# Where a bias is added, which engine adds x to the projection, how many gather buffers there are, and two rows of an expert layer in the gather phase

### What does this kernel compute?

```python
# two residual blocks around layer norms without scale
x = x + _layernorm(attn(_layernorm(x)))
x = x + _layernorm(ffn(_layernorm(x)))

# attn(u): xz = u @ W_in.T; xs, z = halves; xc = silu(conv4(xs) + conv_b)
#          dt = (xc @ W_x.T)[..., :32]; a = softplus(dt @ W_dt.T + b_dt)
#          return (xc * a * silu(z)) @ W_out.T + u
# ffn(u):  logits = u @ W_router; e = argmax(logits)            (4 experts)
#          h = gelu(u @ W1[e] + b1[e])                          (1024 -> 4096)
#          y = h @ Wo + bo + u                                  (4096 -> 1024)
#          return layer_norm(y, ln_gamma, ln_beta)
```

### What was edited?

- `lb_tok` (`ln2 + bo`) is gone, with its 16 VectorE additions and 16 stores. The accumulators `Y` of the output layer are filled from `ln2_tok` in bf16, and VectorE adds `bo` there (`dve_bias`), once for each of the 16 tiles.
- `x2` was a ScalarE step (scale and bias out of PSUM into `n`) and a GpSimd addition. Now VectorE computes `x + scale * projection` out of PSUM in one step per half tile. The norm's constant shift of each token isn't added: it is stored as column 1024 of `x2_tok` and added with the residual at the end. The second norm doesn't see a constant shift.
- There are 16 gather buffers in place of 8.
- Rows 0 and 1 of the first expert layer run in the gather phase, from four weight tiles `wa` of their own; the first `wc` row is `g = 4`.
- The rank step of VectorE is moved in the loop, and that of the last tile is interleaved with the tables.

```diff
+                if 4 <= it < NT:
+                    dve_ranks(v, it - 4, after)
...
-                    v.wait_ge(S["x2_pl"], i + 1)
+                    v.wait_ge(X[sl], 16 * (col // 5 + 1))
+                    v.wait_ge(S["rs2_pl"], i + 1)
+                    for half in range(2):
+                        xh = xt[sl][:, 512 * half:512 * (half + 1)]
+                        ins = v.scalar_tensor_tensor(xh, PS[2 * (i % 2) + half][:], rs[:, col:col + 1], xh,
+                                                     ALU.mult, ALU.add)
+                    ins.then_inc(S["t_ve"], 1)
...
-                if it >= 3 and it < NT:
-                    dve_lb(v, it - 3)
...
-            dve_tables(v, after)
-            for i in range(NT - 3, NT):
-                dve_lb(v, i)
+            dve_tables(v, after, chained)
...
-                    for half in range(2):
-                        ins = s.activation(nb[i % 2][:, 512 * half:512 * (half + 1)], PS[2 * (i % 2) + half][:],
-                                           AF.Identity, scale=rs[:, col:col + 1], bias=nm[:, col:col + 1])
-                    ins.then_inc(S["n_act"], 1)
...
-                    g.tensor_tensor(xt[sl][:], xt[sl][:], nb[it % 2][:], ALU.add).then_inc(S["x2_pl"], 1)
...
+            g.wait_ge(S["op_pe"], NT)
+            for n in range(4):
+                g.dma_start(out=wa[n][:], in_=dr["w1_t"][n]).then_inc(WA[n], 16)
             for i in range(3):
                 g.wait_ge(SL[i], 16 * ((NT - 1 - i) // 3 + 1))
             g.wait_ge(S["idx_ve"], 1)
-            g.wait_ge(S["op_pe"], NT)
             for c in range(NCH):
-                if c >= 8:
-                    g.wait_ge(S["xt_pe"], c - 7)
+                if c >= 16:
+                    g.wait_ge(S["xt_pe"], c - 15)
...
-                if t >= 1:
-                    sp_lb(s, t - 1)
-            sp_lb(s, NT - 1)
...
+                        t.wait_ge(S["t_ve"], it - 1)
                     pe_outproj(t, it, 0)
...
+            for m in range(2):
+                if s >= 3:
+                    t.wait_ge(S["g_act"], 2 * (s - 3) + m + 1)
+                for k in range(8):
+                    if s == 0 and k % 4 == 0:
+                        t.wait_ge(WA[2 * m + k // 4], 16)
+                    ins = t.matmul(ps_first(s, m), wa[2 * m + k // 4][:, bass.ds(v + 128 * (k % 4), 128)],
+                                   xs_slot(s)[:, k, :], start=(k == 0), stop=(k == 7), skip_group_check=True)
+                ins.then_inc(S["f1_pe"], 1)
...
+        def dve_bias(v, t):
+
+            v.wait_ge(YI[t % 8], 16 * (t // 8 + 1))
+            y = Y[t % 8]
+            v.tensor_add(y[:], y[:], T["bo"][:]).then_inc(S["yb_ve"], 1)
...
-                    v.tensor_add(Y[tile % 8][:], Y[tile % 8][:], T[f"x2g{tile % 5}"][:]).then_inc(S["res_ve"], 1)
+                    x2 = T[f"x2g{tile % 5}"]
+                    v.scalar_tensor_tensor(Y[tile % 8][:], Y[tile % 8][:], x2[:, D:D + 1], x2[:, 0:D],
+                                           ALU.add, ALU.add).then_inc(S["res_ve"], 1)
+                if 9 <= f <= 12:
+                    dve_bias(v, f + 3)
```

More of the change, by code:

```diff
@@ L21 @@
 LW = 2052
+X2W = 1025
 NWIN = 11
@@ L193, in build @@
     for i in range(5):
-        sb(f"x{i}", [128, 1024], F32, R3 + 98304 + 4096 * i)
+        sb(f"x{i}", [128, X2W], F32, R3 + 98304 + 4128 * i)
     for i in range(2):
-        sb(f"lnb{i}", [128, 1024], BF16, R3 + 118784 + 2048 * i)
-        sb(f"n{i}", [128, 1024], F32, R3 + 122880 + 4096 * i)
-    sb("dt", [32, 2048], BF16, R3 + 118784)
+        sb(f"lnb{i}", [128, 1024], BF16, R3 + 118944 + 2048 * i)
+    sb("dt", [32, 2048], BF16, R3 + 118944)
     sb("h", [128, H_COLS], BF16, R3)
-    for i in range(8):
+    for i in range(4):
+        sb(f"wa{i}", [128, 2048], BF16, R3 + 16384 + 4096 * i)
+    for i in range(16):
         sb(f"xg{i}", [128, 1024], BF16, R3 + 65536 + 2048 * i)
     sb("row", [128, TOK + WIN], F32, R3 + 81920)
-    sb("bo", [128, 1024], F32, R1 + 12288)
-    for i in range(2):
-        sb(f"lbo{i}", [128, 1024], F32, R1 + 16384 + 4096 * i)
     lnT = T["lnT"][:].rearrange("p (k w) -> p k w", w=LW)
@@ L222, in build @@
     ab = [T[f"ab{i}"] for i in range(4)]
-    nb = [T["n0"], T["n1"]]
+    wa = [T[f"wa{i}"] for i in range(4)]
     Y = [T[f"Y{i}"] for i in range(8)]
@@ L259, in ps_slot, with ps_first @@
         return PS[(0, 1, 2, 3, 4, 5, 7)[s % 7]][:, c:c + width(s)]
-    def ps_first(s):
-        return PS[s % 6][:, 0:width(s)]
+    def ps_first(s, m):
+        return PS[(2 * s + m) % 6][:, 0:width(s)]
     def f1_at(g, s):
-        return NWIN * (g - 1) + turns[g % 2].index(s) + 1
+        return NWIN * (g - 2) + turns[g % 2].index(s) + 1
     def wc_at(g, s):
-        return NWIN * (g - 2) + turns[g % 2].index(s) + 1
+        return NWIN * (g - 4) + turns[g % 2].index(s) + 1
     def tp_bank(i):
@@ L295, in build @@
         SX = [S[f"sx{i}"] for i in range(5)]
-        GX = [S[f"gx{i}"] for i in range(8)]
+        GX = [S[f"gx{i}"] for i in range(16)]
         YI = [S[f"yi{i}"] for i in range(8)]
-        LS = [S["ls0"], S["ls1"]]
+        WA = [S[f"wa{i}"] for i in range(4)]
         WR = [S[f"wr{i}"] for i in range(8)]
@@ L364, in after, with rstd @@
                 g.wait_ge(S["chain_pl"], chain)
-            def rstd(col, rows, sem):
+            def rstd(col, rows, sem, minus):
                 after(g.tensor_scalar(ve[0:rows, col:col + 1], mv[0:rows, 2 * col + 1:2 * col + 2], EPS_LN, None,
@@ L371, in rstd @@
                                       T["negh"][0:rows, :], ALU.pow))
-                g.tensor_scalar(nm[0:rows, col:col + 1], mv[0:rows, 2 * col:2 * col + 1],
+                g.tensor_scalar(minus, mv[0:rows, 2 * col:2 * col + 1],
                                 rs[0:rows, col:col + 1], -1.0, ALU.mult, ALU.mult).then_inc(sem, 1)
@@ L387, in pool @@
                 g.wait_ge(S["st1_ve"], i + 1)
-                rstd(i, 3 if i == 0 else 128, S["rs1_pl"])
+                rows = 3 if i == 0 else 128
+                rstd(i, rows, S["rs1_pl"], nm[0:rows, i:i + 1])
                 if 2 <= i <= 6:
@@ L410, in pool @@
             g.wait_ge(S["xc_act"], 32)
-            for n in range(3):
+            for n in range(4, 7):
                 load_w1(g, n)
[L413 to L423, removed]
-                    g.tensor_tensor(xt[sl][:], xt[sl][:], nb[it % 2][:], ALU.add).then_inc(S["x2_pl"], 1)
+            for i in range(NT):
+                sl, col = (17 + i) % 5, 33 + i
+                g.wait_ge(X[sl], 16 * ((17 + i) // 5 + 1))
+                g.wait_ge(S["bn1_ve"], i + 1)
+                rstd(17 + i, 128, S["rs2_pl"], xt[sl][:, D:D + 1])
+                g.wait_ge(S["bn2_ve"], i + 1)
+                rstd(col, 128, S["rs3_pl"], nm[:, col:col + 1])
+            g.wait_ge(S["op_pe"], NT)
+            for n in range(4):
+                g.dma_start(out=wa[n][:], in_=dr["w1_t"][n]).then_inc(WA[n], 16)
             for i in range(3):
@@ L427, in pool @@
             g.wait_ge(S["idx_ve"], 1)
-            g.wait_ge(S["op_pe"], NT)
             for c in range(NCH):
-                if c >= 8:
-                    g.wait_ge(S["xt_pe"], c - 7)
-                g.indirect_dma_start(out=T[f"xg{c % 8}"][:], out_offset=None, in_=ln2_tok,
+                if c >= 16:
+                    g.wait_ge(S["xt_pe"], c - 15)
+                g.indirect_dma_start(out=T[f"xg{c % 16}"][:], out_offset=None, in_=ln2_tok,
                                      in_offset=bass.IndirectOffsetOnAxis(ap=T["idxw"][:, c:c + 1], axis=0)
[L434 to L439, removed]
+                                     ).then_inc(GX[c % 16], 16)
+            for n in range(7, 64):
+                g.wait_ge(S["wc_ve"], wc_at(n - 3, 10))
                 load_w1(g, n)
@@ L536, in pe @@
                     pe_xp(t, 31)
+                if 0 <= it - 5:
+                    pe_inverse(t, it - 5)
                 if 0 <= it - 4 < NT:
@@ L558, in pe @@
                 pe_first_row(t, s, ereg)
-            for g in range(2, 64):
-                if g % 2 == 0 and 4 <= g <= 14:
+            for g in range(4, 64):
+                if g % 2 == 0 and g <= 14:
                     pe_order(t, g // 2 - 2)
@@ L713, in pe_logits @@
                 t.wait_ge(S["smallr"], 48)
+            if i >= NT - 3:
+                t.wait_ge(S["pos_ve"], i)
             for k in range(8):
@@ L760, in pe_win_transpose @@
                     ins = t.transpose(PB[6 + c % 2][:, 128 * k:128 * (k + 1)],
-                                      T[f"xg{c % 8}"][:, 128 * k:128 * (k + 1)], T["id_bf"][:])
+                                      T[f"xg{c % 16}"][:, 128 * k:128 * (k + 1)], T["id_bf"][:])
                 ins.then_inc(S["xt_pe"], 1)
         def pe_first_row(t, s, ereg):
-            if s == 0:
-                t.wait_ge(WQ[0], 16)
-                t.wait_ge(WQ[1], 16)
             t.wait_ge(S["xt_ve"], chunk0(s) + width(s) // 128)
-            if s >= 6:
-                t.wait_ge(S["g_act"], s - 5)
```

(121 more changed lines are left out.)

57 lines of the change are left out of this document (18 added, 39 removed), and 2 rows, old and new, of the table SEMS.

### What did one profiled run look like?

The page is one execution under the profiler, slowest core; times in us unless marked ns, Lnnn a source line. Parts: engine busy times, 40 slices in busy tenths (PEclk is TensorE's granted clock), DMA queues, the critical chain, the costliest instruction groups (busy, mean ns, idle before and its releaser), DMA issues.

```text
span 1049.9 us, 18488 instructions; the slowest of 8 cores (1035.3 to 1049.9 us)
## 1 busy us (share of the span) xinstructions
PE 939.8 (90%) x6405; PEld 546.6 (52%) x6405; DVE 617.2 (59%) x1673; ACT 523.8 (50%) x974; POOL 269.1 (26%) x401
## 2 busy tenths in 40 slices
PE   2799999899999999922789999999999999999991
PEld 1344444344334444411678888888886444444440
DVE  4598676578666999883455455555553020254853
ACT  4465544577868785430156455555555000065863
POOL 4232211111015555524311111111113211134441
PEclk9899999999999999966999999999999999999996
DMA  9777558576343556518387666666668987987561
GB/s 229 156 133 131 76 70 111 73 108 101 60 81 111 180 193 208 183 61 227 84 133 120 103 118 117 118 120 115 122 120 137 243 113 110 171 190 235 173 222 71
DMA packets 54242, 142.51 MB, mean 136 GB/s; under 512 B 6179, under 2 KB 14627, under 8 KB 54150
## 3 DMA queue, kind: packets, MB, share of 16 engines
q0 software_dynamic: 41472, 101.83, 53.1%
q1 hardware_dynamic: 12678, 39.50, 12.3%
HBM read 183.62 MB, written 29.36 MB: 203 GB/s over the span
## 4 chain that ended last, share of the span: by engine, by line
PE 80%; DVE 9%; issue 4%; DMA 3%; ACT 2%; POOL 0%; SPq 0%; DVEq 0%; ACTq 0%; POOLq 0%
PE ps L789 23%; PE ps L624 21%; PE ps L579 11%; PE ps L686 8%; PE ps L604 5%; PE ps L593 5%; DVE wc L1097 2%; PE ps L663 1%; PE ps L677 1%; PE ps L760 1%; DMA x<-x_loc 1%; DVE acc L986 1%; PE ps L774 1%; DMA xg<-ln_tok,idxw 1%; DVE oh L892 1%
## 5 line engine op out<-in xcount | busy, mean ns | idle before, releaser
L789 PE MATMUL ps<-xsT,wc 128*128 128x256 bf16 (+1 forms) x2728 | 272.9, 259 | 7.4 <-DVE wc L1097 3.6
L789 PEld LDWEIGHTS ps<-xsT,wc 128*128 128x128 bf16 x2728 | 231.7, 98 | 48.2 <-DVE wc L1097 16.8
L1306 ACT ACTIVATE h<-ps,b1w 128x256 f32 (+1 forms) x352 | 157.3, 447 | 167.3 <-PE ps L789 111.7
L624 PE MATMUL ps<-lnT,win 128*128 128x512 bf16 (+1 forms) x1152 | 235.7, 361 | 5.3 <-issue 3.7
L1097 DVE COPY wc<-wq 128x512 bf16 x682 | 158.5, 288 | 125.3 <-PE ps L789 110.6
L624 PEld LDWEIGHTS ps<-lnT,win 128*128 128x128 bf16 x1152 | 101.8, 99 | 136.5 <-issue 25.8
L986 DVE SCALAR_TENSOR_TENSOR acc<-xs,conv_w,acc 128x512 f32<-128x512 bf16 x192 | 129.8, 744 | 0.0
L686 PE MATMUL ps<-wout,y 128*128 128x512 bf16 x512 | 117.6, 383 | 0.0
L579 PE MATMUL ps<-wq,h 128*128 128x512 bf16 x512 | 110.7, 379 | 1.7 <-ACT h L1306 1.7
L1238 ACT ACTIVATE junk<-Y,fsc 128x1024 bf16<-128x1024 f32 x32 | 36.5, 1140 | 148.3 <-DVE fsc L953 143.1
L486 POOL DMA_DIRECT2D wq<-w_t x64 | 34.2, 535 | 274.8 <-DVE wc L1097 236.3
(11 more groups left out here) (166 smaller groups left out, 971.2 us busy)
## 6 DMA issues: line engine op xcount, KB each, us to landing
wq<-w_t POOLq DMA_DIRECT2D x64, 512.0 KB, 6.1
x<-x_loc SPq DMA_DIRECT2D x32, 512.0 KB, 5.8
win<-w_in_t POOLq DMA_DIRECT2D x64, 256.0 KB, 4.6
x_tok<-x SPq DMA_DIRECT2D x16, 512.0 KB, 7.2
lb_tok<-lbo SPq DMA_DIRECT2D x16, 512.0 KB, 6.4
wq<-wo_t POOLq DMA_DIRECT2D x16, 512.0 KB, 7.1
h<-wo_t POOLq DMA_DIRECT2D x7, 1024.0 KB, 12.5
wout<-w_out_t POOLq DMA_DIRECT2D x8, 512.0 KB, 6.3
```

The source lines that it names most:

```text
L624: ins = t.matmul(PS[q % 4][:, 0:n], win[slot][:, 128 * k:128 * (k + 1)], lnT[:, k, c0:c0 + n], start=(k == 0), stop=(k == 7))
L789: ins = t.matmul(ps_slot(s), wc[:, 512 * s + 128 * k:512 * s + 128 * (k + 1)], xs_slot(s)[:, 4 * kh + k, :], start=(kh == 0 and k == 0 and ...
L1306: s.activation(h[:, bass.ds(v + hrow(m), width(w))], ps, AF.Gelu, bias=T["b1w"][:, 32 * w + m:32 * w + m + 1]).then_inc(S["g_act"], 1)
```

### What were the times without the change?

| | before |
|---|---|
| time, median of 3 runs | 1052.29 us (1052.17 to 1084.46) |
| profiled execution, its own time | 1051.87 us |
| span of its slowest core | 1049.9 us |
| PE (TensorE matmul) busy | 939.8 us, 90% |
| DVE (VectorE) busy | 617.2 us, 59% |
| ACT (ScalarE) busy | 523.8 us, 50% |
| POOL (GpSimd) busy | 269.1 us, 26% |
| PE busy from 450 to 490 us of the span | 2.79 + 1.14 + 0.20 + 0.14 = 4.27 us |
| granted TensorE clock from 460 to 490 us | 0.50 of full speed |

### What was expected?

Projection fills TensorE until 446 us; then a serial stretch leaves it almost idle until tokens land at 489.9 us. 1052.3 - 12.4 - 11 - 1.5 + 0.5 = 1028, with a less crowded landing 1027 us, range 1018 to 1038.

### What happened to the run time?

Run time went down by 0.93%.

The changed kernel took 1040.55 us (median of 5 runs, 1040.21 to 1041.49), the kernel before 1052.17 us (1048.75 to 1084.46, 5 runs). The ratio is 0.9907 with a 95% interval of [0.9886, 0.9928]: 0.9% faster, by 12 us where 25 us were forecast. The 1084.46 us comes from a slow run, one in which the cores of a die show a lower granted clock, and is not in the ratio.

The account below looks back on a forecast made before the run.

Parts of the forecast that it names:

- gather phase: From the first gather through two expert rows: both rows run there from resident weights, 40 us against 51 us, gain 11 us.
- clock and holes: Within the gather-phase sum: an estimated 6 us for the lower clock and remaining holes.
- The tail of the last tile: After the output projection: shorter steps (2.8 us), last rank step (1.2 us), ln2 store not queued; gather starts 12.4 us earlier.
- The projection on VectorE: Output projection: VectorE loses the bias add and GpSimd's blocking, gains 1.4 us a tile; 1.5 us of gain taken.
- The rival: Output projection: bank release waits for in-order, 95% busy VectorE, 2 us lost per tile, about 1060 us; slower given 0.03.
- The bias adds in the output layer: Sixteen VectorE adds of 1.2 us, mostly in its idle time under TensorE; 0.5 us charged.

Follow-up runs that it names:

- run 16: Not a run's label: in "lets GpSimd run 16 gathers ahead" run is a verb; the changed kernel has this limit and took 1040.55 us.

### Why was the prediction wrong?

The forecast was 1027 us, 25 us faster; the kernel took 1040.55 us, about 12 us faster. The direction was right and the size half.

**The main cause.** The stretch in which the gathered tokens come in (the gather phase) was to give 11 us and gave nothing on the slowest core. When GpSimd issues its indirect gathers without a pause, TensorE's signals reach VectorE, ScalarE and GpSimd of cores 0 to 3 late, by up to 12 us. On core 3 a chunk of 128 tokens was transposed by 476.6 us and copied at 494.1 us, because its signal and the one before it came late, while core 5 copied its first four chunks about 1 us apart. The delays of VectorE's 19 copies on core 3 add up to 17.2 us after the change and 8.9 us before it, and on core 5 to nothing. The changed kernel lets GpSimd run 16 gathers ahead of the transposes. With 4 in place of 16 and nothing else changed, it took 1027.56 us, and the 16 us between the dies vanished; with 8 it took 1032.3 us. The 16 buffers put alone into the kernel before made it slower, 1056.92 us against 1050.42 us. With plain DMAs of as many rows, in the tokens' own order, in place of the gathers the changed kernel took 1025.68 us, and no signal was late.

**The step that failed.** The prediction summed the gather phase from the work: 8.9 us to the first landing, 8.6 us of transposes, 16.6 us for the two expert rows and an estimated 6 us for the lower clock and the remaining holes, 40 us in place of 51 us. From the first gather to the start of the expert row after these two, core 3 took 53.0 us before (480.9 to 533.8 us) and 53.8 us after (467.7 to 521.5 us). The term that was too small is the one for clock and holes. The first chunk is taken up 6.0 us after the first gather, and with the work as summed 22.6 us are left for it in place of 6 us. It had no place for signals that come late; the holes were put down to the waits that the change takes away. The trace before held a sign against that. From 500 to 510 us core 3 had TensorE busy 5.04 us and core 5 8.54 us, with DMA shares of 0.58 and 0.77, and three copies of core 3 had waited for a releaser called "remote", up to 2.9 us. The rows before the change are the window of core 3, the same window of core 5 (PE, PEld, DVE, ACT, POOL, PEclk, DMA share, GB/s) and the longest of those waits:

```profile
500.00:510.00 10.00, 5.04 (x62) 4.20 (x60) 3.70 (x6) 1.41 (x3) 5.04 (x6) 1.00 0.58 157
500.00:510.00 10.00, 8.54 (x111) 7.61 (x107) 5.77 (x9) 2.18 (x5) 4.58 (x5) 1.00 0.77 195
...
508.89 1.29 DVE L920 COPY xsT<-ps 128x1024 bf16<-128x1024 bf16 x2 [2.88 <-remote]
```

With 4 gathers ahead the same stretch took 40.2 us on core 3 (468.2 to 508.4 us), and with 16 it took 36.9 us on core 5 (467.5 to 504.5 us): as a sum of the work alone, 40 us was a good estimate.

**The tail of the last tile: right in the sum, the split a little off.** The gather was to start 12.4 us earlier, plus 1.5 us from the projection; it started 13.2 us earlier on core 3. The indices were ready 5.5 us earlier (466.65 in place of 472.13 us), as summed, but of this 2.4 us came from the projection (the last tile's statistics begin at 444.84 in place of 447.22 us) and 3.1 us from the shorter tail, where 1.5 and 4.0 us were forecast. The rest, 7.7 us, is the last `ln2` store, which no longer waits behind the stores of the biased copy.

**The projection on VectorE: right.** The rival held that TensorE would wait for an in-order VectorE that is 95% busy. VectorE's busy time went down instead, from 74.81 to 64.98 us in the 80 us from 330 to 410 us, though it took over the addition of `x` (13.4 us there). The bias adds went (10.9 us), and so did GpSimd's add. Before, a VectorE step on 128x4 elements took 1.9 us in each of the eight times that it ran beside that add and 0.23 us the one time that it didn't; after, it took 0.23 us. TensorE stayed full, with 79.53 us of the 80.

**The bias adds in the output layer: right.** From the first matmul of the output layer to the last it is 221.22 us before (806.80 to 1028.02) and 221.21 us after (795.47 to 1016.68): the sixteen adds cost nothing, where 0.5 us was charged.

**A loss that the prediction didn't have.** The rest of the first expert layer, from row 2 to its last matmul, took 1.0 us longer on core 3, 272.3 us in place of 271.3 us. The 32 small matmuls that help to make the order list took 4.9 us after and 3.7 us before, which is of that size; with at most 8 gathers ahead they took 3.7 us again and the layer 270.7 us. No run isolates it.

**By sum.** 13.2 us from the earlier gather, less 0.8 us lost in the gather phase and 1.0 us in the expert layer, leave 11.4 us; core 3's span fell by 11.2 us.

### What carries over to other kernels?

More buffers for indirect gathers aren't free slack. Here the kernel was faster when GpSimd could run only 8 or 4 gathers ahead of the transposes (1032.3 and 1027.56 us) than with 16 (1040.55 us). A gather of 256 KB takes 4.6 us to land and 1.22 us to issue, so that four ahead nearly cover it: the undisturbed die lost 2.1 us by the limit. Before a phase is summed from the work of the engine that should fill it, look at the same phase on all cores: where one die has holes and the other none, something limits it that the sum doesn't have. A wait on "remote" or "another core or an unknown queue" in a kernel whose cores don't talk can be a signal that came late; compare it with the end of the instruction that gives it.

### What did the runs show of the hardware?

A burst of indirect gathers can delay the signals of another engine. On cores 0 to 3 TensorE's semaphore increments came up to 12 us late during the burst of the changed kernel and up to 15.4 us late without the loads of the four weight tiles ahead of it, to all engines that wait for them. When plain DMAs carried as many rows, every copy began within 0.4 us of the start of the last transpose or of the end of the copy before it. VectorE's signals to TensorE were prompt in the same stretch: the copy of chunk 1 ended at 482.29 us, and TensorE went on at 482.44 us. The number of transfers in flight doesn't make the delay: it is about four with the gathers (4.6 us to land, one issued every 1.22 us), and up to the limit of 16 with the plain DMAs (10.7 us to land, one issued every 0.53 us); both are estimates from these times. The Trainium skill ("Perfetto Trace Analysis", section "Tensor Engine Instruction (MATMUL, LD_WEIGHTS)") states that the end shown for a matmul is an estimate, and that the semaphore update is pushed only when PSUM has acknowledged the bytes and has then to propagate. By that rule the 12 us can lie in the acknowledgement or in the way of the update, with the matmul shown as ended in both cases; the trace agrees so far that the semaphore is recorded to go up only at 494.02 us, for transposes shown as ended at 476.6 us, and that TensorE's next matmuls are shown to run in between. No run here tells the two apart.

The profile's time of a gather on GpSimd (0.95 us) is that of its issue; on core 5 it lands 4.6 us after the issue began. The Trainium skill says so too ("Perfetto Trace Analysis", section "DMA Instruction — SWDGE (GPSIMD)", the path of DMAs issued from GpSimd: the end that the profiler reports is that of descriptor generation, not of the data movement), and the trace agrees.

What stays open: what it is in the indirect gathers that delays the signals, their unbroken issue by GpSimd (with a limit of 4 it pauses between them, and it issues a plain DMA in 0.53 us) or something in the indirect transfer itself; why only TensorE's signals were seen to be late; and why cores 0 to 3 meet it in every profiled execution with gathers, while cores 4 to 7, which issue as steadily, had none except cores 6 and 7 in one.
